# The first gate row of a mixture-of-experts layer by memory instead of by TensorE, and a new order of the row loads

**Profile.** One profiled execution on the slowest core, in us unless ns is written; L12 is line 12 of the kernel. 1 busy time (PEld: TensorE's weight loads), 2 busy tenths in 40 slices (PEclk: granted clock), 3 DMA queues, 4 the chain that ended last, 5 costly groups with the idle time before them and its releaser, 6 DMA issues.

```text
span 107.3 us, 1746 instructions; the slowest of 8 cores (106.2 to 107.3 us)
## 1 busy us (share of the span) xinstructions
PE 101.7 (95%) x598; PEld 88.4 (82%) x598; DVE 78.1 (73%) x204; ACT 52.1 (49%) x114; POOL 36.7 (34%) x35
## 2 busy tenths in 40 slices
PE   6988899999999999999999999999999999999990
PEld 6985589879999899797988888888888888888880
DVE  0279999897946788962489165996999997777481
ACT  4034728669745347645692864463646532222200
POOL 0001490459696400019200074564477530000000
PEclk9999999999999999999999999999999999999999
DMA  2989999200600700002740038899953600000005
GB/s 62 213 190 287 374 270 309 76 0 0 177 21 0 186 15 0 0 0 47 199 137 14 12 77 187 200 272 270 257 212 116 275 0 0 0 6 0 0 0 196
DMA packets 4360, 12.50 MB, mean 116 GB/s; under 512 B 624, under 2 KB 1136, under 8 KB 3968
## 3 DMA queue, kind: packets, MB, share of 16 engines
q1 hardware_dynamic: 4208, 12.33, 40.7%
q10 hardware_dynamic: 144, 0.07, 0.2%
HBM read 11.83 MB, written 0.56 MB: 115 GB/s over the span
## 4 chain that ended last, share of the span: by engine, by line
PE 86%; DMA 5%; DVE 3%; ACT 2%; issue 1%; SPq 0%; DVEq 0%
PE bank L509 27%; PE bank L544 23%; PE bank L387 7%; PE bank L315 6%; DMA x_tok<-x 5%; PE bank L446 3%; PE bank L344 3%; PE bank L555 3%; PE bank L298 2%; PE bank L434 2%; PE bank L471 1%; PE bank L305 1%; PE bank L379 1%; ACT f_hi L700 1%; PE bank L400 1%; PE bank L426 1%
## 5 line engine op out<-in xcount | busy, mean ns | idle before, releaser
L1159 POOL TENSOR_TENSOR w_lo<-raw_f,w_hi 128x512 fp32r<-128x512 f32 x20 | 25.7, 1295 | 35.5 <-ACT w_hi L689 22.7
L720 ACT ACTIVATE xT_hi<-bank 128x512 fp32r<-128x512 f32 x20 | 12.0, 600 | 21.7 <-DVE bank L1055 21.6
L1062 DVE TENSOR_TENSOR xT_lo<-bank,xT_hi 128x512 fp32r<-128x512 f32 x20 | 13.6, 682 | 3.4 <-ACT xT_hi L720 3.3
L509 PE MATMUL bank<-f_hi,w_hi 128*128 128x512 f32 (+1 forms) x48 | 13.5, 364 | 0.5 <-ACT f_hi L700 0.5
L509 PE MATMUL bank<-f_lo,w_hi 128*128 128x512 f32 (+1 forms) x48 | 13.3, 358 | 0.0
L509 PE MATMUL bank<-f_hi,w_lo 128*128 128x512 f32 (+1 forms) x48 | 13.1, 353 | 0.0
L689 ACT ACTIVATE w_hi<-raw_f 128x512 fp32r<-128x512 f32 x20 | 12.2, 625 | 0.0
L298 PE MATMUL bank<-ones_c 128*128 128x128 f32 x70 | 10.5, 311 | 1.3 <-DVE eps_c L1066 1.1
L1055 DVE SCALAR_TENSOR_TENSOR bank<-bank,e_chan 128x512 f32<-128x512 f32 x16 | 11.2, 699 | 0.5
L298 PEld LDWEIGHTS bank<-ones_c 128*128 128x128 f32 x70 | 9.9, 224 | 1.5 <-DVE eps_c L1066 1.1
L544 PE MATMUL bank<-xT_lo,w_hi 128*128 128x512 f32 x36 | 11.1, 389 | 0.0
(11 more groups left out here) (156 smaller groups left out, 174.3 us busy)
## 6 DMA issues: line engine op xcount, KB each, us to landing
raw_f<-weights SPq DMA_DIRECT2D x10, 512.0 KB, 8.3
e_tok<-g_dram SPq DMA_DIRECT2D x2, 1024.0 KB, 6.5
x_tok<-x SPq DMA_DIRECT2D x4, 256.0 KB, 6.1
xn<-g_dram SPq DMA_DIRECT2D x1, 1024.0 KB, 9.8
xn<-g_dram SPq DMA_DIRECT2D x1, 512.0 KB, 7.0
row_c<-rows SPq DMA_DIRECT2D x1, 392.0 KB, 7.7
raw_k<-weights SPq DMA_DIRECT2D x1, 256.0 KB, 6.8
raw_q<-weights SPq DMA_DIRECT2D x1, 256.0 KB, 7.8
```

The lines of the kernel that those rows point to most:

```text
L509: mm = pe.matmul(bank[:, HID_BANKS[j % len(HID_BANKS)], tokens], w[:, at:at + P], a[:, k, tokens], start=n == 0, stop=n == 3 * KC - 1)
L720: a.activation(y_hi[:, j % HB, :], y, ACT.Copy).then_inc(y_hi_done, 1)
L1062: v.tensor_tensor(y_lo[:, j % HB, :], bank[:, Y_BANKS[j % YR], :], y_hi[:, j % HB, :].bitcast(F32), ALU.subtract).then_inc(y_lo_done, 1)
L1159: g.tensor_tensor(w_lo[:, f_columns(j)], f_raw(j), w_hi[:, f_columns(j)].bitcast(F32), ALU.subtract).then_inc(f_w_lo, 1)
```

**Starting point.**

| what | value |
|---|---|
| measured time, median of 3 | 109.06 us (108.58 to 109.28) |
| the profiled execution, its own time | 109.07 us |
| its span | 107.3 us |
| TensorE products busy | 101.7 us, 95% |
| VectorE busy | 78.1 us, 73% |
| ScalarE busy | 52.1 us, 49% |
| chain that ended last: TensorE, DMA, VectorE | 86%, 5%, 3% |
| `weigh`, first and second product, mean of one | 687 and 699 ns |
| granted TensorE clock in all slices | 0.9 or more |

**Reference program.**

```python
def relu2(x): return jnp.square(jax.nn.relu(x))
...
combine = jnp.zeros((T, N_EXPERTS)).at[rows, topk_idx].add(topk_w)
def body(acc, inp):
    wu, wd, cw = inp
    y = relu2(x2 @ wu.T) @ wd.T
    return (acc + cw[:, None] * y, None)
routed, _ = jax.lax.scan(body, jnp.zeros_like(x2), (up_w, down_w, combine.T))
out = routed + relu2(x2 @ shared_up.T) @ shared_down.T
```

**Patch.** TensorE no longer spreads row 0. It is loaded alone. Row 1, and behind it rows 2 and 3, are loaded when row 0 has landed, and rows 4 to 7 when row 1 has. The later loads of SyncE keep their order behind these. `down(0)` waits for the copy of the turned gates instead of the spread row.

```diff
-PE_SPREAD = 1
-G_LOADS = ((PE_SPREAD, 2), (2, 4), (4, 8), (8, 12), (12, 16))
-G_BANK, SPREAD_BANK = 5, (6,)
+G_LOADS = ((0, 1), (1, 2), (2, 4), (4, 8), (8, 12), (12, 16))
+G_BANK = 5
...
                 if n == 0:
                     sp.wait_ge(g_saved, 16)
+                if n == 1:
+
+                    sp.wait_ge(g_spread[0], 16)
                 if lo == GB:
-
-                    sp.wait_ge(g_spread[0], 16)
+                    sp.wait_ge(g_spread[1], 16)
...
-            for n in range(3):
+            for n in range(4):
                 g_load(n)
             f_load(8)
             f_load(9)
-            g_load(3)
             g_load(4)
+            g_load(5)
...
-            def g_rows(e):
-
-                if SPREAD_BANK[e] == G_BANK:
-                    pe.wait_ge(gT_out, 1)
-                for t in range(OWN):
-                    mm = pe.matmul(bank[:, SPREAD_BANK[e], t * P:(t + 1) * P],
-                                   r_root[:, t, e:e + 1].broadcast_to([P, P]), ident, start=True, stop=True)
-                mm.then_inc(g_rows_full, 1)
...
             def down(j):
                 if j == 0:
 
-                    pe.wait_ge(g_rows_out, PE_SPREAD)
+                    pe.wait_ge(gT_out, 1)
...
             g_turn()
-            for e in range(PE_SPREAD):
-                g_rows(e)
             up(EARLY + 3)
...
                     g_out()
-                    g_rows_copy(0)
...
-                if e < PE_SPREAD:
-                    dve.wait_ge(g_rows_out, e + 1)
```

More of the change, by code:

```diff
@@ L197, in layer_kernel @@
         gT_full, gT_out, g_saved = sem("gT_full"), sem("gT_out"), sem("g_saved")
-        g_rows_full, g_rows_out = sem("g_rows_full"), sem("g_rows_out")
         g_spread = [sem(f"g_spread{k}") for k in range(len(G_LOADS))]
@@ L742, in g_out @@
                 a.activation(g_chan, bank[0:E, G_BANK, :], ACT.Copy).then_inc(gT_out, 1)
-            def g_rows_copy(e):
-                act.wait_ge(g_rows_full, e + 1)
-                a.activation(g_of(e), bank[:, SPREAD_BANK[e], :], ACT.Copy).then_inc(g_rows_out, 1)
             act.dma_start(ident_c[:], identity).then_inc(ident_in, 16)
```

**Predicted.** TensorE was taken to bound this stretch, fed by VectorE's chain from the gate rows. Serial row landings delay chunk 4's last down pass by 4.1 us, with nothing lost or regained after: 113.0 us, 111.3 to 114.7 in 8 cases of 10.

**Effect.** The edit cost 4.8% of the run time.

| | before | changed |
|---|---|---|
| time, median | 108.97 us (108.58 to 109.28) | 114.15 us (113.05 to 115.58) |
| ratio | | 1.0478, 95% interval 1.0418 to 1.0537 |
| profiled execution, its own time | 109.07 us | 114.13 us |
| its spans by core | 106.2 to 107.3 us | 107.4 to 112.3 us |

The forecast was 113.0 us.

What follows compares the result with a forecast made beforehand.

Steps and rivals of the forecast that it cites:

- the two row loads one after the other: Row 1, issued only after row 0 landed, lands at 70.3 us, making chunk 4's last down pass 4.1 us late.
- The sum of the waits: Row 0's 4.2 us, row 1's 5.2, then 2.28 to chunk 4's last down pass: 72.6 us instead of 68.48.
- the landing of row 0: Row 0 loaded alone, issued at 60.92 us, was to take about 4.2 us and land at 65.1.
- that of row 1: Row 1, with rows 2 and 3 behind it, was to land 5.2 us after its issue, at 70.3 us.
- The split between TensorE's two stalls: Chunk 8's up product was to stall 1 us; chunk 4's last down pass was to start 4.1 us late overall.
- Dropping the four products with which TensorE spread row 0: Saves some 0.7 us of TensorE's time, making it ready for chunk 8's up product at about 65.5 us.
- so nothing more is lost: After chunk 4's late pass, VectorE's 2 us a chunk gains on TensorE's 2.7: no further loss, nothing given back.
- The forecast's rival: Single rows land in 2.3 us, row 1 at 65.7, and 0.7 us is kept: 108.4 us; no separate chance given.
- Just in time: Rows 4 to 7, loaded after row 1, come later too, at about 78 us, but still soon enough.

**Why the prediction was right, and what it missed.**

**The main cause was named rightly: the two row loads one after the other.** Once row 1 is issued only when row 0 has landed, VectorE's product for expert 1 comes a whole landing later, chunk 4's low half stands behind it on VectorE, and TensorE, which has no other work there, waits. The change took the kernel from 108.97 to 114.15 us, 5.2 us, where 4 us was forecast. With that one wait taken out and all else of the change left in, the kernel took 109.87 us. With the old way of making row 0 and only the serial wait added, it took 114.07 us. So the wait made nearly all of the loss, and leaving row 0 to memory without it cost 0.65%.

**The sum of the waits came out to the tenth, in part by luck.** The forecast gave the landing of row 0 4.2 us and that of row 1 5.2 us; they took 4.68 and 4.73 us. One was half a microsecond too short and the other as much too long, so that together 9.41 us stand against 9.4. The last pass of chunk 4's down product, for which TensorE needs the low half, was to start 11.7 us after the first row load's issue; it started 71.81 - 60.20 = 11.61 us after it, where it was 68.48 - 60.92 = 7.56 us before. That is 4.05 us late, for a forecast of 4.1. The split between TensorE's two stalls was less good: the one ahead of chunk 8's up product was to be 1 us and was 1.83, since row 0 alone landed no faster than 4.68 us.

**Dropping the four products with which TensorE spread row 0 gave what was expected, and it did not pay.** TensorE stood ready for chunk 8 at 66.57 - 1.83 = 64.74 us, 4.54 us after the row load's issue, against 66.21 - 60.92 = 5.29 us before: 0.75 us saved, forecast as 0.7. It went into the stall that row 0's landing made.

**The step that failed is "so nothing more is lost" behind the stall.** The forecast let VectorE, at 2 us a chunk, gain on TensorE at 2.7 once row 1 was there, and put the rest of the way at its old length. TensorE indeed never waited for VectorE again, but the stalls took the clock along. On the two slowest cores the granted clock fell to 0.50 (1.2 GHz) behind the stall, and a pair of products took up to 1.05 us instead of 0.62. The way from chunk 4's last pass to the end was 40.49 us on the slowest core and 38.84 us on one that kept its clock, so this term, which the sum lacks, is 1.65 us. Between two cores with nearly the same stalls, in a later run of the changed kernel, it was 1.49 us. The slowest core's account closes: 4.05 us of serial landings, 1.65 us of clock, less 0.72 us because its row load was issued at 60.20 instead of 60.92, is 4.98 us; its span went from 107.3 to 112.3 us. The 0.72 us arose ahead of the change's place: VectorE's reciprocal of the gate scores already began at 51.96 us instead of 52.69. That was luck, and it hid close to half of the missing term in the total.

The Trainium skill, "TensorE: Matmul & The Clock Gate", Part 1, says of this clock that "the default state is throttled, and activity releases the throttle". The trace agrees: 0.50 after the stall, back to 0.94 in the stretch from 75 to 76 us, after three microseconds of dense work.

**The forecast's rival, that single rows land as fast as the 2.3 us store, did not come about:** over the cores of the profiled execution, row 0 alone took 3.0 us (core 4, issued at 59.64 us and used at 62.77) to 4.7 us. **"Just in time" for rows 4 to 7 was right too:** they were forecast for about 78 us, and VectorE, after a wait of 0.30 us, used them at 76.58 us; TensorE did not wait.

**What stays open** is what the kernel would gain with the clock kept on every core. The changed kernel ran twelve times in all. In eleven executions one to four cores showed a mean granted clock of 0.985 or less, and it took 112.98 to 115.58 us; in the one in which all stayed at 1.000 it took 111.58 us. That is a single execution without a trace, so it is a hint and not a measurement. Six idle products in each of TensorE's two stalls kept the clock at 0.996 or more, but held VectorE back by 0.60 us on the slowest core and by up to 2.44 us on others, and the kernel took 112.74 us beside 113.24 us, too near to tell apart. With four in the second stall one or two cores lost the clock again in two of four executions.

**What to carry to other kernels.**

A wait between two loads cost a full landing here, 4.73 us for one row; look in the trace for what stands behind the second load before putting a wait there, also when its data is not needed at once. A producer on a busy engine that hides a load's latency can be worth more than the time it takes there: spreading one row took 0.7 us of TensorE, and without it, with no wait between the loads, the kernel was still 0.65% slower than before. When a sum predicts a stall of TensorE, a term for the granted clock behind the stall belongs in it, and its price is read from a core that kept the clock.

**What the runs showed of the hardware.**

Two rows issued back to back landed almost together. In the changed kernel 256 KB loaded alone took 4.68 us on the slowest core, and the second 256 KB, issued only then, 4.73 us more. With the wait between them taken out, the second 256 KB landed at most 0.5 us after the first, with another 512 KB behind both, which took 5.6 us from issue to landing (7.0 us in the changed kernel). The Trainium skill, "DMA: Bandwidth & Descriptors", section "Anatomy of one DMA — SWDGE (gpsimd) path", gives a transfer that GpSimd issues a fixed part of about 2 us that does not grow with its size, plus bytes over 436 GB/s; by that an estimate for 256 KB would be 2.6 us. These loads were issued from SyncE, and row 0 alone took 3.0 to 4.7 us over the cores, so the figure does not carry over to them; that most of a small load's time does not grow with its size agrees with the 0.5 us between the two rows.

The drop of the clock did not go by the length of the stall alone. In the kernel with the serial wait and TensorE's row kept, cores that stood still for 1.8, 2.1, 2.5 and 2.9 us dropped to a mean of 0.984 or 0.985, one with 2.6 us stayed at 1.000, and those with 1.2 to 1.5 us all stayed there. In a later run of the changed kernel a core with stalls of 1.70 and 2.56 us kept 1.000, and one with 1.76 and 2.55 us dropped to 0.985.
